# The last two attention heads interleaved by query tile, and five attention steps in four slots from the last group on

## The diff under test

It takes the last two heads (30 and 31) together: their units of four rows of chunks are ordered by query tile first and head second, so tile 0 of both heads comes before tile 1 of either. The projection units of the last two blocks are ordered to suit: tiles 0 and 1 of block 46, tiles 0 and 1 of block 47, then tile 2 of both and tile 3 of both. The outputs of both heads are now copied straight into `xn[c]`, where only the last head's were, and the load from device memory brings 30 heads instead of 31. From step 672 on (the start of the last group of four heads) the steps stand five in four slots to the end. The buffer `sg[1]` moves by 2 KB per partition, and the waits are adapted.

```diff
--- before.py
+++ after.py
@@ -35,7 +35,8 @@
     else:
         OBS += [("Q", _g, 2), ("Q", _g, 3)]
 
-PU = [(o, c) for c in range(NC) for o in (0, 1)] + [(o, c) for o in range(2, NOB) for c in range(NC)]
+PU = [(o, c) for c in range(NC) for o in (0, 1)] + [(o, c) for o in range(2, NOB - 2) for c in range(NC)]
+PU += [(NOB - 2, 0), (NOB - 2, 1), (NOB - 1, 0), (NOB - 1, 1)] + [(o, c) for c in (2, 3) for o in (NOB - 2, NOB - 1)]
 NPU = len(PU)
 LAST_PU = {o: p for p, (o, c) in enumerate(PU)}
 PU_OF = {(OBS[o], c): p for p, (o, c) in enumerate(PU)}
@@ -50,16 +51,20 @@
+NPAIR = NQH - 2
+UNITS = [(h, j) for h in range(NPAIR) for j in range(4)]
+UNITS += [(h, j) for j in range(4) for h in (NQH - 2, NQH - 1)]
+UNIT_OF = {x: u for u, x in enumerate(UNITS)}
 CHUNKS = []
-for _h in range(NQH):
-    for _i in range(16):
+for _h, _j in UNITS:
+    for _i in range(4 * _j, 4 * _j + 4):
         if _i < 8:
             CHUNKS.append((_h, _i, 0, _i + 1, True))
         else:
             CHUNKS.append((_h, _i, 0, 8, False))
             CHUNKS.append((_h, _i, 1, _i + 1 - 8, True))
 NCHK = len(CHUNKS)
-UNITS = [(h, j) for h in range(NQH) for j in range(4)]
 
 SCALE_LAG = 2
 T_LAG = 4
@@ -67,16 +72,14 @@
 NP = 6
 NPT = 3
 FIRST_SLOT = 41
-FAST, SLOW = 680, 744
+FAST = 672
 
 
 def slot_of(s):
 
     if s < FAST:
         return FIRST_SLOT + s
-    if s < SLOW:
-        return FIRST_SLOT + FAST + ((s - FAST) * 43 + 63) // 64
-    return FIRST_SLOT + FAST + 43 + s - SLOW
+    return FIRST_SLOT + FAST + ((s - FAST) * 4 + 4) // 5
 
 
 STEPS = {}
@@ -228,7 +231,10 @@
         xs = [sb(p3, f"xs{i}", [128, TC], F32) for i in range(2)]
         outst = [sb(p3, f"outst{i}", [128, TC], F32) for i in range(2)]
         sb(p3, "gap2", [128, 6 * 8 + S], F32)
-        sg = [sb(p3, f"sg{i}", [128, TC], F32) for i in range(2)]
+        sg0 = sb(p3, "sg0", [128, TC], F32)
+        sb(p3, "gap3", [128, TC], F32)
+        sg1 = sb(p3, "sg1", [128, TC], F32)
+    sg = [sg0, sg1]
     gt3 = ost
     wo = [wg[0], wg[1], wgx]
 
@@ -411,7 +417,7 @@
         if s == 0:
             t.wait_ge(s_trig, 2 * NC)
         if r == 0 and b == 0:
-            u = 4 * h + j
+            u = UNIT_OF[(h, j)]
             if u >= 1:
                 t.wait_ge(s_oev, u)
             if h % 4 == 0:
@@ -442,8 +448,8 @@
             if nb == 0:
                 t.wait_ge(d_o[c], 16)
         for h in range(8 * q + 4 * x, 8 * q + 4 * x + 4):
-            if nb == 0 and h == NQH - 1:
-                t.wait_ge(s_oev, 4 * NQH - NC + c + 1)
+            if nb == 0 and h == NPAIR:
+                t.wait_ge(s_oev, UNIT_OF[(NQH - 1, c)] + 1)
             mm = t.matmul(p_pr[k % 2][:], wo[nb % 3][:, h * 128:(h + 1) * 128], xn[c][:, h * TC:(h + 1) * TC],
                           start=(h == 0), stop=(h == NQH - 1))
         if q == 3 and x == 1:
@@ -549,12 +555,12 @@
     def act_evict_o(a, u):
         h, j = UNITS[u]
         a.wait_ge(s_pv, LAST_CHUNK[UNITS[u]] + 1)
-        if h < NQH - 1:
+        if h < NPAIR:
             if u >= 2:
                 a.wait_ge(d_ost[u % 2], 16 * (u // 2))
             a.copy(ost[u % 2][:], p_o[:]).then_inc(s_oev, 1)
         else:
-            a.wait_ge(s_proj, NPU - NC + j + 1)
+            a.wait_ge(s_proj, PU.index((NOB - 1, j)) + 1)
             a.copy(xn[j][:, h * TC:(h + 1) * TC], p_o[:]).then_inc(s_oev, 1)
 
     def act_tail_gate(a, k):
@@ -562,7 +568,7 @@
         a.wait_ge(s_dl, k + 1)
         o = sg[k % 2]
         if k == 0:
-            a.wait_ge(s_qk, 24 * (NQH - 1))
+            a.wait_ge(s_qk, LAST_CHUNK[(NQH - 1, 1)] + 1)
         if k >= 2:
             a.wait_ge(s_gate, k - 1)
         a.activation(o[:], p_pr[k % 2][:], AF.Exp, scale=-1.0).then_inc(s_sig, 1)
@@ -825,7 +831,7 @@
         o, d = sg[k % 2], p_pr[k % 2]
         v.wait_ge(s_sig, 3 * k + 3)
         if k < 2:
-            v.wait_ge(d_ost[k], 16 * (2 * NQH - 2))
+            v.wait_ge(d_ost[k], 16 * 2 * NPAIR)
         v.tensor_tensor(gt3[k % 2][:], d[:], o[:], ALU.mult).then_inc(s_gate, 1)
 
     def dve_output(v, k):
@@ -909,12 +915,12 @@
         y.dma_start(bass.AP(OTs, j * 128 * NQH * TC + h * TC, [[NQH * TC, 128], [1, TC]]), ost[u % 2][:]).then_inc(d_ost[u % 2], 16)
 
     def sp_load_o(y, c):
-        n = 4 * (NQH - 2) + c + 1
+        n = 4 * (NPAIR - 1) + c + 1
         y.wait_ge(d_ost[0], 16 * ((n + 1) // 2))
         y.wait_ge(d_ost[1], 16 * (n // 2))
-        y.wait_ge(s_proj, NPU - NC + c + 1)
-        y.dma_start(xn[c][:, 0:31 * TC],
-                    bass.AP(OTs, c * 128 * NQH * TC, [[NQH * TC, 128], [1, 31 * TC]])).then_inc(d_o[c], 16)
+        y.wait_ge(s_proj, PU.index((NOB - 1, c)) + 1)
+        y.dma_start(xn[c][:, 0:NPAIR * TC],
+                    bass.AP(OTs, c * 128 * NQH * TC, [[NQH * TC, 128], [1, NPAIR * TC]])).then_inc(d_o[c], 16)
 
     def sp_load_xs(y, k):
         nb, c = TILES[k]
@@ -923,14 +929,14 @@
     def sp_program(y):
         y.dma_start(cf_sb[:], bass.AP(cf_in, 0, [[32, 128], [1, 8]])).then_inc(d_cf, 16)
         y.dma_start(tri[:], bass.AP(cf_in, 8, [[32, 128], [1, 16]])).then_inc(d_tri, 16)
-        for u in range(4 * (NQH - 1)):
+        for u in range(4 * NPAIR):
             sp_store_o(y, u)
-            if u == 4 * (NQH - 3):
+            if u == 4 * NPAIR - 4:
                 y.wait_ge(s_pv, 96 * 7)
                 sp_load_xs(y, 0)
                 sp_load_xs(y, 1)
-            if u >= 4 * (NQH - 2):
-                sp_load_o(y, u - 4 * (NQH - 2))
+        for c in range(NC):
+            sp_load_o(y, c)
         for k in range(NT):
             nb, c = TILES[k]
             y.wait_ge(s_out, k + 1)
```

## What the kernel has to compute

```python
xn = _layernorm(x)
q = einsum('bsh,oh->bso', xn, Wq)     # 32 heads of 128; k and v: 8 heads of 128
q = q * cos + rotate_half(q) * sin    # k likewise
scores = einsum('bhqd,bhkd->bhqk', q, k) / sqrt(D)   # causal
out = einsum('bhqk,bhkd->bqhd', softmax(scores), v).reshape(B, S, H * D)
s = einsum('bso,ho->bsh', out, Wo)
g = silu(sum over 4 experts of gates * (xn @ A_e.T) @ B_e.T)   # top 2, rank 16
x = x + s * g
```

## Where the time went without the edit

| what | us |
|---|---|
| median of 2 runs | 3146.85 (3146.34 to 3147.36) |
| the profiled execution: time | 3145.82 |
| its span on the slowest core | 3143.9 |
| PE busy | 3070.5 (98%) |
| DVE busy | 1804.2 (57%) |
| ACT busy | 1547.2 (49%) |
| spans of the 8 cores | 3138.8 to 3144.0 |

### Its profile

One profiled execution on the slowest core, in us unless ns is written; L12 is line 12 of the kernel. 1 busy time (PEld: TensorE's weight loads), 2 busy tenths in 40 slices (PEclk: granted clock), 3 DMA queues, 4 the chain that ended last, 5 costly groups with the idle time before them and its releaser, 6 DMA issues.

```text
span 3143.9 us, 64000 instructions; the slowest of 8 cores (3138.8 to 3144.0 us)
## 1 busy us (share of the span) xinstructions
PE 3070.5 (98%) x21584; PEld 1673.7 (53%) x21584; DVE 1804.2 (57%) x4159; ACT 1547.2 (49%) x3042; POOL 61.6 (2%) x120
## 2 busy tenths in 40 slices
PE   5899999999999999999999999999999999999999
PEld 4545555555555555555555555555444444444444
DVE  1567777777777777777777777787411111111111
ACT  0037767776777777776767777777400000000000
POOL 2000000000000000000000000000000000000000
PEclk9899999999999999999999999999999999999999
DMA  9621111111111111111111111117343443443441
GB/s 157 114 45 36 35 33 29 35 36 37 36 35 25 35 38 36 35 36 23 37 36 37 35 38 23 36 36 246 97 106 102 114 111 97 114 114 95 113 114 67
DMA packets 72603, 206.61 MB, mean 66 GB/s; under 512 B 8288, under 2 KB 24288, under 8 KB 61408
## 3 DMA queue, kind: packets, MB, share of 16 engines
q0 software_dynamic: 16704, 102.87, 19.0%
q1 hardware_dynamic: 55584, 99.65, 9.1%
HBM read 255.55 MB, written 49.81 MB: 97 GB/s over the span
## 4 chain that ended last, share of the span: by engine, by line
PE 93%; DVE 2%; ACT 2%; issue 1%; DMA 1%; another core or an unknown queue 1%; POOL 0%; DVEq 0%; ACTq 0%; POOLq 0%
PE pp L340 41%; PE pp L447 28%; PE p_pt L401 8%; PE p_o L420 7%; PE ps L387 7%; PE pp L434 1%; DMA xn<-xC 1%; ACT ptt L530 1%; PE pg L301 1%; ACT pr L543 1%; DVE xn L621 0%; DMA wg<-Wblk 0%; PE prt L302 0%; DVE negm L818 0%
## 5 line engine op out<-in xcount | busy, mean ns | idle before, releaser
L340 PE MATMUL pp<-xn,wg 128*128 128x512 bf16 x6144 | 1567.3, 381 | 16.6 <-DVE xn L621 10.0
L818 DVE TENSOR_REDUCE negm<-ps 128x1 f32<-128x1024 f32 (+7 forms) x768 | 701.6, 914 | 243.3 <-PE ps L387 189.3
L530 ACT COPY ptt<-p_pt 128x1024 bf16<-128x1024 bf16 (+7 forms) x768 | 585.6, 763 | 446.7 <-PE p_pt L401 443.2
L340 PEld LDWEIGHTS pp<-xn,wg 128*128 128x128 bf16 x6144 | 541.3, 98 | 417.8 <-issue 32.9
L447 PE MATMUL pp<-xn,wg 128*128 128x512 bf16 x2816 | 631.2, 380 | 0.5 <-ACT xn L558 0.4
L840 DVE TENSOR_TENSOR outst<-pp,ost 128x512 f32<-128x512 f32 x128 | 88.5, 692 | 703.3 <-PE pp L447 703.3
L543 ACT ACTIVATE pr<-ps,negm 128x1024 bf16<-128x1024 f32 (+7 forms) x512 | 479.2, 936 | 7.6 <-DVE negm L818 7.1
L577 ACT ACTIVATE ost<-pp 128x512 bf16<-128x512 f32 x120 | 71.6, 597 | 800.2 <-PE pp L434 800.1
L447 PEld LDWEIGHTS pp<-xn,wg 128*128 128x128 bf16 x2816 | 266.5, 98 | 322.0 <-issue 19.4
L401 PEld LDWEIGHTS p_pt<-const_sb,pr 128*128 128x128 bf16 x4352 | 301.7, 98 | 179.0 <-issue 18.3
L401 PE MATMUL p_pt<-const_sb,pr 128*128 128x128 bf16 x4352 | 368.5, 219 | 12.2 <-ACT ptt L530 8.4
(11 more groups left out here) (82 smaller groups left out, 1364.9 us busy)
## 6 DMA issues: line engine op xcount, KB each, us to landing
wg<-Wblk POOLq DMA_DIRECT2D x48, 1024.0 KB, 8.3
xs<-xT SPq DMA_DIRECT2D x128, 256.0 KB, 3.7
outT<-outst SPq DMA_DIRECT2D x128, 256.0 KB, 2.6
wg<-Wo_blk POOLq DMA_DIRECT2D x22, 1024.0 KB, 9.5
xn<-xC POOLq DMA_DIRECT2D x32, 512.0 KB, 66.4
OTs<-ost SPq DMA_DIRECT2D x124, 128.0 KB, 1.7
xn<-OTs SPq DMA_DIRECT2D x4, 3968.0 KB, 15.0
wgx<-Wo_blk POOLq DMA_DIRECT2D x10, 1024.0 KB, 9.6
```

The lines of the kernel that those rows point to most:

```text
L340: mm = t.matmul(p_pr[p % 2][:], wg[o % 2][:, hb * 128:(hb + 1) * 128], xn[c][:, hb * TC:(hb + 1) * TC], start=(hb == 0), stop=(hb == NHB - 1))
L530: a.copy(ptt[s % NPT][:, 0:n], p_pt[:, 0:n]).then_inc(s_teva, 1)
L818: v.tensor_reduce(negm[:, k:k + 1], p_s[s % 2][:, 0:nb * 128], AX.X, ALU.max, negate=True).then_inc(s_max, 1)
```

## A guess before measuring

PE was taken to bound the kernel, so that only its idle time could move. The terms -8 (projections), +3 (tail), +1 (Wo wait) and -1 (gate) summed to -5 us: 3,142 us, from 3,134 to 3,151.

## Measured

Change in run time: +0.64%.

The kernel became slower: its median is 3166.8 us, against some 3146 us before. The ratio is 1.0064 with a 95% interval of 1.005 to 1.0079, some 20 us. These and all later medians and ratios leave out the executions in which the cores of one die ran at a lower clock; with them, the median of the changed kernel's 11 runs is 3167.5 us.

A forecast was written before the change was run, and what follows sets the result against it.

The forecast's parts named there:

- the new wait for Wo: At the first Wo block, loaded five slots (some 14 us) ahead of use beside the xn loads: about 1 us more.
- The first claim: PE bounds the kernel and its matmuls stay the same, so only its idle time between about 1,960 and 2,250 us moves.
- The gain in the projections: Up to the last projection, five steps in four slots instead of three in two give back some 8 us of PE idle.
- VectorE's load: At five steps in four slots, DVE should be busy near 125 us of 160, against 130 at three in two.
- the 4 us of idle: Estimated PE idle per 160 us at five steps in four slots, against 13.0 at three in two.
- The tail: Beside the output tiles, long chunks of the last two heads at five in four lengthen delta matmul waits: 3 us more.
- the 30% more work for VectorE: Beside the output tiles, DVE, busy 57.8 of 90 us before, gets about 30% more to do.
- Two readings of the schedule: The last group's heads start a little earlier, over 84 slots instead of 75; the last step stands in the same slot.
- The way to the other side: In the tail, DVE becomes the limit and the Wo block lands late: idle 8.6 to 20 us or more, about 3,152 us.
- The last term: The gate's wait for a late store of head outputs, which held PE about 1 us, goes: 1 us less.

## Afterwards

### Why the prediction failed

It forecast 3,142 us (3,134 to 3,151), 5 us faster; the kernel took 3,167, 20 us slower.

**The main cause is that the first two Wo blocks land late, behind a burst of loads of head outputs into xn.** The new order of projection units delays the load of block 0 by three units, and three of the four loads into `xn` go out within 10 us of each other ahead of it, the fourth just ahead of block 1. In the changed kernel the two blocks landed 25.1 and 28.9 us after their issue, where they took 8.1 and 9.6 us before. With nothing changed but that the loads into xn[2] and xn[3] wait until block 1 has landed, the blocks took 10.0 and 8.3 us, PE waited for neither, and the kernel took 3151.1 us against 3166.8: 15.7 of the 20 us (14.8 us in the same stretch of work, timed on each core between two fixed events, from the eviction of one projection tile ahead of the change to the issue of the load of Wo block 3: 262.2 against 277.0).

**The step that failed is the new wait for Wo, put at 1 us.** It was known that the first block would be issued about 14 us ahead of its use (measured: 2143.6 to 2158.5, 14.9 us), but its landing was taken from two transfers of before that had at most one big load beside them, 11.8 and 15.1 us; that the loads into `xn` would now go out in a burst was in no term. PE waited 10.5 us for block 0 and 1.8 for block 1. The sum also held block 0 for the one that matters. With PE kept busy by extra matmuls through the wait for block 0, the time stayed at 3166 to 3169 us, since tile 1 then waited for block 1: its landing sets the time.

**Half clock was not in the sum at all.** The first claim was that the matmuls stay the same and so only idle time can move. That held for the work but not for its time: the same matmuls took 5.0 us more on the slowest core (245.3 to 250.3 us busy). The granted clock stood at 0.50 (1.2 instead of 2.4 GHz) for some us behind the 10.5 us of idle and behind two later waits of 2.6 and 3.0 us. Not all of this adds to the time: the first loss lay under the transfer of block 1. The Trainium skill, "TensorE: Matmul & The Clock Gate", section "HAM oscillation — how this bites in real kernels", describes a DMA wait for the next slice of an operand behind which the next tile starts at the low clock; the trace agrees, with 0.50 from 2162 to 2172 us around the start of tile 0 at 2168.9.

**The gain in the projections was right in kind, and smaller.** PE idled less up to the last projection, as forecast; the forecast was 8 us and it measured 5.1 (13.0 to 7.9). VectorE's load was forecast well, 125 of 160 us busy against 126.6 measured, but the 4 us of idle put beside it had no row: a straight line between the two rows that the prediction used (1.3 us of idle at 119 busy, 13.0 at 130) gives some 7, an estimate of 6 us of gain. Those two rows, and the 8.6 us of idle in 90 us beside the output tiles, were also read on core 0, whose trace lacks 392 of the 21584 matmuls. On core 1, which has all of them, PE idled 0.0, 12.3 and 5.7 us in the same stretches.

**The tail was mis-sized.** Forecast were 3 us more for steps at five in four beside output tiles; PE's idle time there rose by 8.5 us (4.6 to 13.1), 7.7 of it waits of the delta matmul for VectorE's output multiply (4.6 to 12.3). That wait had the right name, and the 30% more work for VectorE behind the last projection came out as forecast (51.7 to 67.1 us). With the two loads held back, the heads still taken together, and three steps in two slots and then one per slot, the wait went back to 5.5 to 6.2 us, and the same stretch of work got 3.7 us shorter than with five in four (258.5 against 262.2). So even without the late blocks the change costs about 5 us (3151.1 against 3145.6, ratio 1.0017): what it wins among the projections is less than what it pays beside the output tiles.

**Two readings of the schedule were wrong.** The heads of the last group were to start earlier, over 84 slots instead of 75. Their first step stands in slot 713 in both kernels and their last in slot 789 instead of 787, so it is 77 slots instead of 75; 84 counts the eight steps that drain behind them, for which before had 83. And the last step of all stands one slot later, not in the same slot.

**The way to the other side** named both parts, the limit by VectorE and the late block, with 8.6 us of idle becoming 20 or more, and gave 3,152 us. It came true beyond its size: PE's idle time behind the last projection rose from 5.1 to 26.5 us. It was not carried through to a landing of 25 us or to the clock. The last term, a gate's wait of 0.9 us for a late store that would go, did go, but before it had stood on core 0 alone.

### What to carry to other kernels

When a change moves a load later or bunches loads, don't take its landing from rows where it ran nearly alone: add up the bytes in flight and divide by the rate of the trace while all DMA engines are busy. Here two loads of 3840 KB were in flight when the block of 1024 KB was issued; 8.9 MB at 335 GB/s are 27 us, an estimate, and 25.1 were measured. Look for the transfer whose landing PE must meet last (here the second block), and let loads that have time wait for the ones that don't, by a wait on the issuing queue. Charge idle stretches of some us on a busy TensorE with the half clock behind them. And compare kernels between two fixed events on each core: with the same instructions ahead, the first event of this document lay anywhere from 1989.9 to 1997.3 us.

### What the hardware showed

- A transfer of 1024 KB that landed in 8.1 us nearly alone took 21.0 us when a load of 3968 KB had been issued 0.5 us before it and the next block came 13.5 us behind it; issued beside two such loads in flight it took 25.1 and 28.9 us. The loads into `xn` themselves took 12.9 to 13.6 us for the first three of before, 14 us and more apart, and up to 37.3 in the burst.
- The clock can halve with no long wait before it. With the old pace and both loads held back, core 7's longest PE wait from 2160 to 2172 us was 0.7 us, 2.4 in all, and yet (granted clock is the third column from the end):

```profile
2168.00:2170.00 2.00, 1.42 (x14) 0.89 (x14) 1.16 (x3) 2.00 (x4) 0.53 (x1) 1.00 0.00 0
2170.00:2172.00 2.00, 1.22 (x4) 0.53 (x5) 1.76 (x5) 2.00 (x7) 0.00 (x0) 0.72 0.84 119
2172.00:2174.00 2.00, 2.00 (x13) 1.31 (x11) 1.64 (x5) 0.82 (x2) 0.00 (x0) 0.50 0.99 201
```

- Core 5 of the same execution had the same waits in that stretch and kept its clock. Between the two fixed events it took 258.5 us and core 7 262.4; what decides which core loses its clock was not tried.
